# Paired attribute products in the edge messages, slots numbered before the target records, expert scale vectors loaded with the weights

## The chip, the cores and the metric

The kernel runs on one core of one Trainium2 chip. The metric is the time on the device of one execution, in microseconds (us). TensorE is PE in the rows, its weight loads are PEld, VectorE is DVE, ScalarE is ACT, GpSimd is POOL, and SyncE (SP) only issues transfers.

## The reference

The input is 3125 nodes with 256 features, 53125 directed edges (25000 pairs both ways and the self loops) and 64 attributes for each edge. Four blocks follow each other, each added to x after a layer norm:

```python
x = x + _L0_gnn_ref(_layernorm(x), ...)   # messages over edges, then a GRU cell
x = x + _L0_ffn_ref(_layernorm(x), ...)   # 8 experts, the best 2 for each node
x = x + _L1_gnn_ref(_layernorm(x), ...)   # attention over edges
x = x + _L1_ffn_ref(_layernorm(x), ...)   # shared MLP and 4 small experts
```

The change touches the first two. The first computes for each edge (row, col)

```python
edge_in = concat([h[row], h[col], edge_attr])
msg = relu(edge_in @ W1.T + b1) @ W2.T + b2
agg = segment_sum(msg, row, num_segments=N)
```

and feeds a GRU cell with the sums. The second picks two of eight experts for each node by a softmax, and computes for each of them

```python
xe = xn * ln_g[e] + ln_b[e]
y  = gelu(xe @ W1[e] + b1[e]) @ W2[e] + b2[e]
```

and the weighted sum of the two answers.

## The kernel before

The program is a row of blocks. A block is closed by a barrier of all engines; inside it, several functions are written side by side and each engine runs its parts of them one after the other, in the order in which `build` calls the functions.

**Edge messages** (`message_phase`, line 418). The edges have been sorted by tile of 125 row nodes into 440 blocks of 128 edges (EB). Attributes and two index words of two neighbouring blocks are fetched together (`load`). For each block POOL gathers the 256 features of the column nodes from a table (L456), DVE makes the one-hot matrix of the row nodes (L474), ACT narrows it to bf16 (L500), and TensorE does this, in three stages that lie some blocks apart:

- `turn` (L526, L528): transposes the one-hot matrix, and for every even block also the attributes of the two blocks, in one 128x128 transpose (64 attributes of the one block in partitions 0 to 63, those of the other in 64 to 127);
- `sum_up` (L534, L536): the attribute product, f32, 256 columns, into a bank of `p_pre`, and on top of it three bf16 products with the one-hot matrix, which pick the row nodes' parts;
- `segment` (L544): after DVE has added the gathered rows (`add`, L482) and ACT has applied relu (L513), the f32 product that sums the messages by row node, which DVE adds to the accumulator (`take`, L490).

The attribute product of a block has 64 useful rows only. Its left side `attrT` holds both blocks' attributes in 128 partitions, and the weights `w` exist twice, `w[:, 0, :]` with zeros in the lower 64 partitions and `w[:, 1, :]` with zeros in the upper 64, so that each block's product is one over all 128 rows:

```python
nc.tensor.matmul(p_pre[b % 2][:, 0:D], attrT[b // 2 % 2][:, :], w[:, b % 2, :], start=True, stop=False)
```

`pipelined` (line 41) sets the order: in step s each engine runs its stages for blocks s minus the lag, here segment (7), sum_up (4), turn (2) on TensorE. The first and the last steps are written out; what lies between is a hardware loop whose body holds U = 20 blocks.

**GRU** (`gru_phase`, line 571). Among its products are two with 12 rows, L613, between ones with 128 rows (L612); L602 is a transpose with 12 columns as output partitions. `hidden_gates` has products with 2 rows (L1741) between ones with 128 (L1740).

**Routing** (a block of `build` with six functions): `route_tokens` picks the experts on DVE, with the expert numbers ready at L1887; `load_experts` issues 16 MB of expert weights from SP; `scatter_records` with the name `se_` sends 32 transfers of records that a later phase needs from POOL (L275); `place_tokens` first numbers spare slots on POOL (the iota of L1920), which DVE waits for at L1928 before it works out each token's slot (ready at L1959); `send_tokens` writes 50 tiles of tokens to their slots from POOL (L734); `shift_biases` is 128 small products on TensorE (L754), which wait for all weights.

**Experts** (`expert_phase`, line 765). 56 blocks of 128 tokens: transpose (L817), copy (L849), the weights times the scale vector `gain` on DVE (L870), first product (L827), gelu (L856), second product (L837), and the addition of the output bias `b2s` on DVE (L878). Its SP queue issues `gain` (L790), `b2s`, 1 MB (L791), and then the token loads (L797); DVE waits for both of the first two before anything.

## Time and profile before

| | |
|---|---|
| three runs | 2802.02, 2803.00, 2808.74 us, median 2803.0 |
| profiled execution, time on the device | 2804.74 us |
| its span, first to last instruction | 2802.9 us |
| mean granted TensorE clock, share of full speed | 0.847 |
| busy over the span: TensorE, weight loads, DVE, ACT, POOL | 76%, 57%, 60%, 37%, 66% |
| edge messages, first to last instruction of TensorE | 607 to 1224 us |
| GRU | 1228 to 1352 us |
| routing and placing | 1353 to 1480 us |
| experts | 1480 to 1972 us |

Phases follow each other with barriers, so the busy shares of the whole span say little; each phase has its own limit. The profiled execution is 1.7 us above the median of the runs.

### The profile page before, as it was taken

The numbers are of one execution on the slowest core, as the hardware profiler recorded it, in microseconds if no ns is written. First come the engines' busy times: TensorE is split into PE (matmuls) and PEld (weight loads), VectorE is DVE, ScalarE is ACT, GpSimd is POOL, SyncE is SP. The second block draws the span as 40 slices with busy tenths as digits, with TensorE's granted clock in tenths as the row PEclk, the third lists the DMA queues.
The fourth block names the chain that finished last, engine by engine and source line by source line (L and its number), as shares of the span: only waits on it lengthen the run. The fifth ranks groups of instructions, "written<-read, shape, count | busy, mean of one in ns | idle before, by whom it ended". The sixth has DMA issues, their size and how long they took to land. (4 is left out here: it accounts for less than half of the span.)

```text
span 2802.9 us, 52549 instructions
## 1 busy us (share of the span) xinstructions
PE 2132.6 (76%) x10419; PEld 1588.5 (57%) x10420; DVE 1671.4 (60%) x5478; ACT 1050.9 (37%) x3540; POOL 1845.6 (66%) x1991
## 2 busy tenths in 40 slices
PE   1007699739999999979677999996577666676787
PEld 0003233228888888854576999994355555555455
DVE  8827881037777777758601222225588888887556
ACT  0002011126666666633202333335444444444432
POOL 3767777767766666647566777776577777776420
PEclk9559555569999999989657999997788999988899
DMA  7343444435544444553631111114444444447000
GB/s 263 69 102 90 81 92 88 95 71 131 129 118 119 117 118 118 115 154 101 252 92 45 37 36 38 36 34 117 99 104 106 105 105 105 105 104 121 1 15 32
DMA packets 396567, 270.62 MB, mean 97 GB/s; under 512 B 306059, under 2 KB 344537, under 8 KB 395458
## 3 DMA queue, kind: packets, MB, share of 16 engines
q0 software_dynamic: 74816, 146.67, 20.4%
q1 hardware_dynamic: 308508, 98.71, 14.8%
q10 hardware_dynamic: 13158, 24.28, 2.7%
q8 instruction: 32, 0.52, 0.1%
q14 instruction: 53, 0.43, 0.1%
HBM read 198.32 MB, written 70.55 MB: 96 GB/s over the span
## 5 line engine op out<-in xcount | busy, mean ns | idle before, releaser
L925 POOL DMA_INDIRECT sb_a_got<-scratch_table,sb_a_rec x464 | 448.7, 967 | 159.1 <-issue 111.5
L456 POOL DMA_INDIRECT sb_m_got<-scratch_b_table,sb_m_tail x440 | 416.3, 946 | 195.0 <-issue 113.6
L1478 POOL DMA_INDIRECT scratch_recs<-sb_rec,sb_ss_pos x384 | 370.7, 965 | 132.9 <-issue 123.7
L1044 PE MATMUL ps_a_po<-sb_a_got,sb_a_probT 128*125 128x258 f32 x928 | 297.3, 449 | 169.4 <-issue 129.2
L275 POOL DMA_INDIRECT scratch_recs<-sb_sd_rec,sb_sd_pos x304 | 303.1, 997 | 106.2 <-issue 90.7
L1044 PEld LDWEIGHTS ps_a_po<-sb_a_got,sb_a_probT 128*125 128x125 f32 x928 | 182.4, 219 | 221.2 <-issue 173.1
L544 PE MATMUL ps_m_seg<-sb_m_msg,sb_m_oh 128*125 128x257 f32 x880 | 285.8, 407 | 11.5 <-issue 11.2
L534 PE MATMUL ps_m_pre<-sb_w1c,sb_m_attrT 128*128 128x256 f32 x880 | 263.3, 381 | 0.4 <-ACT sb_m_ohT L508 0.4
L482 DVE TENSOR_TENSOR sb_m_msg<-ps_m_pre,sb_m_got 128x256 f32<-128x256 f32 x440 | 186.3, 423 | 96.5 <-PE ps_m_pre L536 91.0
L490 DVE TENSOR_TENSOR sb_acc<-sb_acc,ps_m_seg 125x257 f32 x440 | 186.0, 423 | 59.8 <-issue 34.9
L856 ACT ACTIVATE sb_e_hid<-ps_e_ph,sb_b1s 128x128 f32<-128x128 f32 x448 | 121.7, 382 | 266.3 <-PE ps_e_ph L827 266.2
L1009 ACT ACTIVATE sb_a_score<-sb_a_score,sb_a_top 125x256 f32<-125x256 f32 x232 | 117.8, 508 | 268.2 <-DVE sb_peak L978 195.7
L827 PEld LDWEIGHTS ps_e_ph<-sb_e_tokT,sb_e_wg 128*128 128x128 f32 x1792 | 213.7, 196 | 8.2 <-ACT sb_e_tokT L849 5.4
L827 PE MATMUL ps_e_ph<-sb_e_tokT,sb_e_wg 128*128 128x128 f32 x1792 | 214.2, 279 | 4.8 <-ACT sb_e_tokT L849 3.7
L536 PE MATMUL ps_m_pre<-sb_a,sb_m_ohT 125*128 x1320 | 217.5, 273 | 0.0
L878 DVE TENSOR_TENSOR sb_e_ans<-ps_e_py,sb_e_b 128x256 f32<-128x256 f32 x56 | 23.8, 424 | 312.1 <-PE ps_e_py L837 312.1
L837 PE MATMUL ps_e_py<-sb_w2s,sb_e_hid 128*128 x896 | 202.5, 379 | 0.0
L513 ACT ACTIVATE sb_m_msg<-sb_m_msg 128x256 f32<-128x256 f32 x440 | 185.3, 421 | 25.5 <-DVE sb_m_msg L482 24.3
L534 PEld LDWEIGHTS ps_m_pre<-sb_w1c,sb_m_attrT 128*128 128x128 f32 x880 | 167.7, 191 | 25.1 <-ACT sb_m_ohT L508 0.6
L837 PEld LDWEIGHTS ps_e_py<-sb_w2s,sb_e_hid 128*128 128x128 f32 x896 | 166.0, 190 | 20.3
L947 DVE TENSOR_SCALAR sb_a_mark<-sb_a_mark,sb_a_got 128x125 f32<-128x125 f32 x464 | 126.8, 331 | 82.5 <-DMA sb_a_got<-scratch_table,sb_a_rec 80.8
L536 PEld LDWEIGHTS ps_m_pre<-sb_a,sb_m_ohT 125*128 125x128 bf16 x1320 | 129.1, 98 | 70.1 <-issue 0.5
(367 smaller groups left out, 4405.8 us busy)
## 6 DMA issues: line engine op xcount, KB each, us to landing
scratch_recs<-sb_fs_blank SPq DMA_DIRECT2D x22, 660.0 KB, 9.9
sb_m_attr<-scratch_recs SPq DMA_DIRECT2D x220, 64.0 KB
sb_rec<-in_edge_attr SPq DMA_DIRECT2D x26, 512.0 KB
scratch_gates<-sb_hg_row ACTq DMA_DIRECT2D x25, 375.0 KB
sb_g_gate<-scratch_gates SPq DMA_DIRECT2D x25, 375.0 KB
sb_w1s<-in_L_ffn_W SPq DMA_DIRECT2D x8, 1024.0 KB, 13.1
sb_w2s<-in_L_ffn_W SPq DMA_DIRECT2D x8, 1024.0 KB, 11.3
sb_a_got<-scratch_table,sb_a_rec POOLq DMA_INDIRECT x464
```

The costliest lines, as they stand in the source:

```text
L275: nc.gpsimd.indirect_dma_start(out=recs, out_offset=bass.IndirectOffsetOnAxis(ap=pos[b][:, g:g + 1].bitcast(U32), axis=0), in_=rec[b][:, g ...
L456: nc.gpsimd.indirect_dma_start(out=got[b][:, :], out_offset=None, in_=b_table, in_offset=bass.IndirectOffsetOnAxis(ap=tail[b // 2][:, b % ...
L482: nc.vector.tensor_tensor(msg[b % 4][:, 0:D], p_pre[b % 2][:, 0:D], got[b][:, :], ALU.add).then_inc(added, 1)
L490: nc.vector.tensor_tensor(sums, sums, p_seg[b % 2][:, 0:D + 1], ALU.add).then_inc(taken, 1)
L534: nc.tensor.matmul(p_pre[b % 2][:, 0:D], attrT[b // 2 % 2][:, :], w[:, b % 2, :], start=True, stop=False)
L536: last = nc.tensor.matmul(p_pre[b % 2][:, 0:D], ohT[b % 4][:, :], tile_of(m.a, t)[:, i * D:(i + 1) * D], start=False, stop=(i == 2))
L544: nc.tensor.matmul(p_seg[b % 2][:, 0:D + 1], oh[b][:, :], msg[b % 4][:, :], start=True, stop=True).then_inc(summed, 1)
L827: last = nc.tensor.matmul(p_h[b][j // 4][:, (j % 4) * B:(j % 4 + 1) * B], wg[b][:, i, j * B:(j + 1) * B], tokT[b][:, i, :], start=(i == 0) ...
L837: last = nc.tensor.matmul(p_y[b][:, 0:D], hid[b][:, j, :], tile_of(w2s, e * 8 + j), start=(j == 0), stop=(j == 7))
L925: nc.gpsimd.indirect_dma_start(out=got[b][:, h, :], out_offset=None, in_=table, in_offset=bass.IndirectOffsetOnAxis(ap=rec[b][:, h, 1:2].b ...
L1044: last = nc.tensor.matmul(p_o[b % 2][:, 0:HC], probT[b % 4][:, h * T:(h + 1) * T], got[b][:, h, :], start=(h == 0), stop=(h == 1))
L1478: nc.gpsimd.indirect_dma_start(out=recs, out_offset=bass.IndirectOffsetOnAxis(ap=at.bitcast(U32), axis=0), in_=rec[b][:, g, :], in_offset= ...
```

## The change

Six edits:

- U, the number of blocks in the body of the message loop, is 24 in place of 20 (a multiple of 2, 3 and 4).
- `p_t` has one buffer in place of two and `p_pre` three in place of two; the phase still fills eight banks.
- In `sum_up` the attribute products of two neighbouring blocks stand together, ahead of the even block's three bf16 products. Each is over 64 rows only: rows 0 to 63 of `attrT` with rows 0 to 63 of `w[:, 0, :]`, then rows 64 to 127 of `attrT` with the same rows of `w[:, 1, :]`. The built program gives them tiles of 64x128 of the array, at rows 0 and 64; all others of this phase have 128x128.
- The iota of the slots moves from `place_tokens` to `load_experts`, which `build` calls before the `se_` scatter.
- `gain` becomes a tile of the surrounding scope and is loaded behind the expert weights, on the weights' semaphore; the three waits for the weights ask for 16 more.
- DVE no longer waits for `b2s` at the start of `expert_phase` but at each addition.

```diff
-U = 20
+U = 24
...
-        p_t = [a.ps(f"m_pt{b}", [B, 512]) for b in range(2)]
+        p_t = a.ps("m_pt", [B, 512])
...
-        p_pre = [a.ps(f"m_pre{b}", [B, 512]) for b in range(2)]
+        p_pre = [a.ps(f"m_pre{b}", [B, 512]) for b in range(3)]
...
             def sum_up(k, b, t):
                 q = U * k + b
                 pe.wait_ge(copied, q + 1)
-                after(pe, added, q - 1)
-                nc.tensor.matmul(p_pre[b % 2][:, 0:D], attrT[b // 2 % 2][:, :], w[:, b % 2, :], start=True, stop=False)
+                if b % 2 == 0:
+                    after(pe, added, q - 1)
+                    for h in range(2):
+                        half = slice(h * EA, (h + 1) * EA)
+                        nc.tensor.matmul(p_pre[(b + h) % 3][:, 0:D], attrT[b // 2 % 2][half, :], w[half, h, :],
+                                         start=True, stop=False)
                 for i in range(3):
-                    last = nc.tensor.matmul(p_pre[b % 2][:, 0:D], ohT[b % 4][:, :],
+                    last = nc.tensor.matmul(p_pre[b % 3][:, 0:D], ohT[b % 4][:, :],
                                             tile_of(m.a, t)[:, i * D:(i + 1) * D], start=False, stop=(i == 2))
                 last.then_inc(pre, 1)
...
-def load_experts(nc, m, w1, w2, ln_b, b1, shared=None):
+def load_experts(nc, m, w1, w2, ln_b, b1, ln_g, shared=None):
...
+        @block.gpsimd
+        def _(pool):
+            nc.gpsimd.iota(m.slot[:, :], pattern=[[B - T, 2 * NT]], base=MB * B - T, channel_multiplier=1).then_inc(m.spared, 1)
...
+            sp.dma_start(m.gain[:, :], ln_g).then_inc(m.weights_in, 16)
...
-            pe.wait_ge(m.weights_in, 32 * NEX)
+            pe.wait_ge(m.weights_in, 32 * NEX + 16)
...
-            sp.dma_start(gain[:, :], ln_g).then_inc(small_in, 16)
             sp.dma_start(b2s[:, :, :].rearrange("p e d -> p (e d)"), row_to_all(b2, B)).then_inc(small_in, 16)
...
-            dve.wait_ge(small_in, 32)
-            dve.wait_ge(m.weights_in, 32 * NEX)
+            dve.wait_ge(m.weights_in, 32 * NEX + 16)
...
                 dve.wait_ge(down, q + 1)
+                dve.wait_ge(small_in, 16)
                 after(dve, stored[b], 16 * k)
...
-        @block.gpsimd
-        def _(pool):
-            nc.gpsimd.iota(m.slot[:, :], pattern=[[B - T, 2 * NT]], base=MB * B - T, channel_multiplier=1).then_inc(spared, 1)
...
-            dve.wait_ge(spared, 1)
+            dve.wait_ge(m.spared, 1)
```

**TensorE in the message phase, before.** A name's number is its buffer; ISA rows set an address and are no matmul.

```order
L544 MATMUL ps_m_seg0<-sb_m_msg0,sb_m_oh8 125x257 [waits m_taken,m_relued]
L534 MATMUL ps_m_pre1<-sb_w1c,sb_m_attrT1 128x256 [waits m_added,m_copied]
L536 ISA
L536 MATMUL ps_m_pre1<-sb_a,sb_m_ohT3 128x256
...
L528 MATMUL ps_m_poh1<-sb_ident_b,sb_m_thin1 125x128 [waits m_copied,m_thinned]
L544 MATMUL ps_m_seg1<-sb_m_msg1,sb_m_oh9 125x257 [waits m_taken,m_relued]
L534 MATMUL ps_m_pre0<-sb_w1c,sb_m_attrT0 128x256 [waits m_added,m_copied]
L536 ISA
L536 MATMUL ps_m_pre0<-sb_a,sb_m_ohT0 128x256
```

Every block has one attribute product (L534), between the segment product of an older block and its own three bf16 products.

**TensorE at the same place, with the change.**

```order
L548 MATMUL ps_m_seg1<-sb_m_msg3,sb_m_oh11 125x257 [waits m_taken,m_relued]
L537 MATMUL ps_m_pre2<-sb_w1c,sb_m_attrT1 128x256 [waits m_added,m_copied]
L537 MATMUL ps_m_pre0<-sb_w1c,sb_m_attrT1 128x256
L540 ISA
L540 MATMUL ps_m_pre2<-sb_a,sb_m_ohT2 128x256
...
L526 MATMUL ps_m_pt<-sb_ident,sb_m_attr8 128x128 [waits m_rec_in8,m_copied,m_thinned]
L528 MATMUL ps_m_poh0<-sb_ident_b,sb_m_thin0 125x128
L548 MATMUL ps_m_seg0<-sb_m_msg0,sb_m_oh12 125x257 [waits m_taken,m_relued]
L540 ISA [waits m_copied]
L540 MATMUL ps_m_pre0<-sb_a,sb_m_ohT3 128x256
```

Two attribute products (L537) follow each other every second block, into two banks; the odd block goes from its segment product straight to its bf16 products.

**POOL in the routing block, before**, from the second half of the `se_` scatter (L275) to the tokens (L734).

```order
L275 DMA scratch_recs<-sb_se_rec,sb_se_pos 59808x2 [waits se_built]
L275 DMA scratch_recs<-sb_se_rec,sb_se_pos 59808x2 x15
L1918 UNCONDITIONAL_BRANCH [waits indirect37,indirect36]
L1920 IOTA sb_slot 128x50
L729 UNCONDITIONAL_BRANCH
L734 DMA scratch_tokens<-sb_xn,sb_slot 7424x256 [waits slotted,normed]
L734 DMA scratch_tokens<-sb_xn,sb_slot 7424x256 x49
```

**POOL in the same block, with the change.**

```order
L718 UNCONDITIONAL_BRANCH [waits barrier_Pool_Activation_PE_DVE_SP_gather]
L720 IOTA sb_slot 128x50
...
L275 DMA scratch_recs<-sb_se_rec,sb_se_pos 59808x2 [waits se_built]
L275 DMA scratch_recs<-sb_se_rec,sb_se_pos 59808x2 x15
L738 UNCONDITIONAL_BRANCH [waits indirect41,indirect40]
L743 DMA scratch_tokens<-sb_xn,sb_slot 7424x256 [waits slotted,normed]
```

The iota is now the first instruction of the block; the wait for the scatter's transfers (the two `indirect` semaphores) still stands ahead of the tokens.

## Rows read from the trace of the kernel before

**Rows 1.** Busy time by stretch, the message phase: us, then busy us of each engine, clock, DMA.

```profile
607.00:1224.30 617.30, 605.42 (x3740) 500.36 (x3740) 460.75 (x1323) 390.78 (x1538) 413.56 (x438) 1.00 0.50 117
```

**Rows 2.** Timeline of TensorE, two blocks of the messages: start, us busy, engine, line.

```profile
899.82 0.27 PE L526 MATMUL ps_m_pt<-sb_ident,sb_m_attr 128*128 128x128 f32 x1
899.93 0.22 PE L528 MATMUL ps_m_poh<-sb_ident_b,sb_m_thin 128*125 128x128 bf16 x1
899.99 0.65 PE L544 MATMUL ps_m_seg<-sb_m_msg,sb_m_oh 128*125 128x257 f32 x2
900.48 0.59 PE L534 MATMUL ps_m_pre<-sb_w1c,sb_m_attrT 128*128 128x256 f32 x2
900.91 0.49 PE L536 MATMUL ps_m_pre<-sb_a,sb_m_ohT 125*128 x3
...
902.54 0.27 PE L526 MATMUL ps_m_pt<-sb_ident,sb_m_attr 128*128 128x128 f32 x1
```

**Rows 3.** Groups by line, the gathers: xcount, busy us, mean ns; idle before and its releasers.

```profile
L456 POOL DMA_INDIRECT sb_m_got<-scratch_b_table,sb_m_tail x440 | 416.3, 946 | 195.0 <-issue 113.6 <-DVE sb_m_msg L482 45.2 <-DMA sb_m_attr<-scratch_recs 36.2
```

**Rows 4.** Timeline of TensorE, one tile of the GRU at full clock.

```profile
1254.40 0.32 PE L613 MATMUL ps_g_pn<-sb_fold_parts,sb_g_cT 12*125 12x256 bf16 x1
1254.65 0.43 PE L600 MATMUL ps_g_ps<-sb_ident,sb_acc 125*128 125x125 f32 x2
1255.01 0.22 PE L602 MATMUL ps_g_pc<-sb_ident_b,sb_g_count 125*12 125x125 bf16 x1
1255.16 1.98 PE L612 MATMUL ps_g_prz<-sb_fold,sb_g_sT 128*125 128x512 f32 x4
1257.07 0.42 PE L613 MATMUL ps_g_prz<-sb_fold_parts,sb_g_cT 12*125 12x512 bf16 x1
1257.43 1.13 PE L612 MATMUL ps_g_pn<-sb_fold,sb_g_sT 128*125 128x256 f32 x4
1258.49 0.32 PE L613 MATMUL ps_g_pn<-sb_fold_parts,sb_g_cT 12*125 12x256 bf16 x1
```

**Rows 5.** Timeline of TensorE, the hidden gates, at half clock.

```profile
422.13 2.07 PE L1740 MATMUL ps_hg_pt<-sb_fw_wih,sb_hg_hT 128*125 128x256 f32 x4
...
424.12 1.21 PE L1741 MATMUL ps_hg_pt<-sb_hg_rows,sb_ones 2*125 2x256 f32 x2
```

**Rows 6.** Waits of TensorE, 560 to 1240 us: total us, times, longest.

```profile
PE ps_m_seg L544 <- issue: 11.2, 20, 0.6
```

**Rows 7.** Timeline of ACT in the messages, the copy behind the transpose of 902.65.

```profile
903.07 0.27 ACT L508 COPY sb_m_ohT<-ps_m_poh 125x128 bf16<-125x128 bf16 x1
...
903.43 0.43 ACT L513 ACTIVATE sb_m_msg<-sb_m_msg 128x256 f32<-128x256 f32 x1
```

**Rows 8.** Timeline of the routing block, all engines.

```profile
1400.12 0.17 POOL L1920 IOTA sb_slot<- 128x50 int32 x1 [4.32 <-DMA scratch_recs<-sb_se_rec,sb_se_pos]
1400.35 0.06 DVE L1928 MEMSET sb_dm_cum<- 125x1 f32 x1 [9.43 <-POOL sb_slot L1920]
...
1403.64 54.75 PE L754 MATMUL ps_b_pb<-sb_b_shift,sb_w1s 128*128 128x1 f32 x256
...
1407.75 0.19 DVE L1959 CAST sb_slot<-sb_dm_posf 125x50 int32<-125x50 f32 x1
...
1408.73 0.98 POOL L734 DMA_INDIRECT scratch_tokens<-sb_xn,sb_slot  x1 [8.45 <-DVE sb_slot L1959]
...
1470.71 0.96 POOL L734 DMA_INDIRECT scratch_tokens<-sb_xn,sb_slot  x1 [0.30 <-issue]
```

**Rows 9.** Timeline of the start of the experts, all engines.

```profile
1480.25 0.34 SPq L790 DMA_DIRECT2D sb_e_gain<-in_ln_g_cols  x1
...
1486.04 2.18 DVE L870 TENSOR_SCALAR sb_e_wg<-sb_w1s,sb_e_gain 128x1024 f32 x3 [27.31 <-DMA sb_e_b<-in_b_row]
1486.58 0.37 ACT L849 COPY sb_e_tokT<-ps_e_pt 128x256 f32<-128x256 f32 x1 [95.52 <-PE ps_e_pt L817]
...
1487.70 0.55 PE L827 MATMUL ps_e_ph<-sb_e_tokT,sb_e_wg 128*128 128x128 f32 x1 [1.16 <-DVE sb_e_wg L870]
```

More of the change, by code:

```diff
@@ L481, in add @@
                 after(dve, summed, q - 3)
-                nc.vector.tensor_tensor(msg[b % 4][:, 0:D], p_pre[b % 2][:, 0:D], got[b][:, :], ALU.add).then_inc(added, 1)
+                nc.vector.tensor_tensor(msg[b % 4][:, 0:D], p_pre[b % 3][:, 0:D], got[b][:, :], ALU.add).then_inc(added, 1)
             def take(k, b, t):
@@ L506, in copy @@
                 if b % 2 == 0:
-                    nc.scalar.copy(attrT[b // 2 % 2][:, :], p_t[b // 2 % 2][:, 0:B])
+                    nc.scalar.copy(attrT[b // 2 % 2][:, :], p_t[:, 0:B])
                 nc.scalar.copy(ohT[b % 4][:, :], p_oh[b % 2][:, 0:B]).then_inc(copied, 1)
@@ L525, in turn @@
                     pe.wait_ge(rec_in[b // 2], 32 * (k + 1))
-                    nc.tensor.transpose(p_t[b // 2 % 2][:, 0:B], attr[b // 2][:, :, :].rearrange("p h a -> p (h a)"),
+                    nc.tensor.transpose(p_t[:, 0:B], attr[b // 2][:, :, :].rearrange("p h a -> p (h a)"),
                                         m.ident[:, :])
@@ L704, in normalize @@
         return normed
-def load_experts(nc, m, w1, w2, ln_b, b1, shared=None):
+def load_experts(nc, m, w1, w2, ln_b, b1, ln_g, shared=None):
     with phase(nc, shared) as a:
         m.shift = a.sb("b_shift", [B, NEX * 2])
-        m.small_in = a.sem("b_small")
+        m.small_in, m.spared = a.sem("b_small"), a.sem("spared")
         block = a.block()
+        @block.gpsimd
+        def _(pool):
+            nc.gpsimd.iota(m.slot[:, :], pattern=[[B - T, 2 * NT]], base=MB * B - T, channel_multiplier=1).then_inc(m.spared, 1)
         @block.sync
@@ L762, in _, with expert_phase @@
             nc.vector.tensor_tensor(m.b1s[:, :], p_b[:, 0:8 * NEX], m.b1s[:, :], ALU.add)
-def expert_phase(nc, m, tokens, answers, ln_g, b2, shared=None):
+def expert_phase(nc, m, tokens, answers, b2, shared=None):
     with phase(nc, shared) as a:
         w1s, w2s = m.w1s, m.w2s
-        gain = a.sb("e_gain", [B, NEX * 2])
-        b1s = m.b1s
+        gain, b1s = m.gain, m.b1s
         b2s = a.sb("e_b2", [B, NEX, D])
@@ L809, in _ @@
         def _(pe):
-            pe.wait_ge(m.weights_in, 32 * NEX)
+            pe.wait_ge(m.weights_in, 32 * NEX + 16)
             def turn(k, b):
@@ L1913, in place_tokens @@
         p_total = a.ps("dm_p_total", [B, 512])
-        counted, summed, bucketed, stored, chain, spared = (
-            a.sem("dm_" + s) for s in ("counted", "summed", "bucketed", "stored", "chain", "spared"))
+        counted, summed, bucketed, stored, chain = (
+            a.sem("dm_" + s) for s in ("counted", "summed", "bucketed", "stored", "chain"))
         block = a.block()
-        @block.gpsimd
-        def _(pool):
-            nc.gpsimd.iota(m.slot[:, :], pattern=[[B - T, 2 * NT]], base=MB * B - T, channel_multiplier=1).then_inc(spared, 1)
         @block.vector
@@ L2204, in build @@
             m.b1s = c.sb("b1s", [B, NEX * 8])
+            m.gain = c.sb("e_gain", [B, NEX * 2])
             m.w1s = c.sb("w1s", [B, NEX * 2, HID])
@@ L2212, in build @@
                     route_tokens(nc, m, io["L0_ffn_Wr"], io["L0_ffn_br"], side)
-                    load_experts(nc, m, io["L0_ffn_W1"], io["L0_ffn_W2"], io["ln_b_cols"], io["b1_cols"], side)
+                    load_experts(nc, m, io["L0_ffn_W1"], io["L0_ffn_W2"], io["ln_b_cols"], io["b1_cols"],
+                                 io["ln_g_cols"], side)
                     scatter_records(nc, m, "se_", io["recs2"], m.dst_pos, m.dst_local, m.src_i, None, side, EARLY,
@@ L2219, in build @@
             with phase(nc) as side:
-                expert_phase(nc, m, io["tokens"], io["answers"], io["ln_g_cols"], io["b2_row"], side)
+                expert_phase(nc, m, io["tokens"], io["answers"], io["b2_row"], side)
                 scatter_records(nc, m, "sd_", io["recs2"], m.dst_pos, m.dst_local, m.src_i, None, side, MIDDLE)
```

## The prediction, before the changed kernel ran

> **What bounds the kernel now.** I read the busy time by stretch first, to see which engine fills each phase that the change touches. In the message phase TensorE is busy 605 of 617 us at the full 2.4 GHz; DVE has 461, ACT 391 and POOL 414 [rows 1]. So TensorE sets the pace there, and the timeline shows how it is made up. From one attribute transpose to the next, that is for two blocks, it takes 2.72 us, all steps start to start: 0.11 to the one-hot transpose, 0.06 to the segment product, 0.49 to the attribute product, 0.43 to the bf16 products, then about 0.33 for these three [rows 2]. The attribute product is the 0.43, twice in a pair of blocks. It stands as two matmul records of 256 columns, each about 0.215 us. The bf16 products are 0.11 each.
>
> The routing block is ruled by POOL instead: it sends 50 tiles of tokens up to 1471.7 us, while the bias products of TensorE end at 1458.4. Ahead of that, DVE stood still for 9.43 us until POOL had numbered the slots, and POOL had numbered them only at 1400.1, behind its scatter [rows 8]. In the experts only the start is touched, where DVE waited for the output biases [rows 9].
>
> **The attribute products (the term that decides).** Per pair of blocks two products over 128 rows, 0.86 us, become two over 64 rows in different halves of the array. Two things change.
>
> *What may run beside each other.* A product is two records, each behind its own weight load, and records run in program order: lower half first and second, upper half first and second. Neighbours in different halves are only the second and the third. If these two run together and the others one by one, the pair needs three records' time, 0.645 us, and 0.215 us are saved. No row of this trace has two products in different halves; the bounds are nothing saved and half of 0.86, 0.43. I take 0.215, because the records of one product show as serial in every row of this phase.
>
> *What the change of shape costs.* The rows to look at are those where a product of few rows or columns stands between full ones. In a GRU tile at full clock [rows 4] there are six such changes from 1254.40 to 1258.49: out of L613 (12 rows), into L602 (12 columns), out of it, into L613, out of it, and into the next L613. The columns alone would take, with the durations of rows 2: 0.11 for the first L613, 0.22 for the two transposes, 0.06 for L602, 4 x 0.43 for L612 with 512 columns, 0.22 for L613 with 512, 4 x 0.215 for L612 with 256. That makes 3.19 us; the rows show 4.09. The 0.90 us left are 0.15 for each change. At half clock the same: four records of 256 columns would take 4 x 0.43 = 1.72, and 1.99 pass before the two-row product starts [rows 5], 0.27 for one change. In the message phase, where all tiles are full, no such gap stands between attribute product and bf16 products. The new pair of products enters the half-array shape and leaves it once, so 2 x 0.15 = 0.30 us. The lower bound is twice the cheapest change, out of L602 (0.15 less 0.06): 0.18. The upper one is a whole visit of L613: 1.06 less 0.86 before it and 0.25 less 0.11 in it, 0.34.
>
> The page "TensorEngine Tiling (Array Packing)" of the Trainium skill says under Key Properties that changing the tiling mode drains TensorE, while tiles of one mode work independently. The gaps of rows 4 agree. By its table under Theoretical Speedup, up to twofold for 64 rows, the sum would be that of the second rival below.
>
> Per pair this is -0.215 + 0.30 = +0.085, and with 220 pairs **+18.7 us**.
>
> **U = 24.** Steps are the same, in number too; the loop now turns 16 times in place of 20, and the rest is written out. TensorE sits idle at 20 loop ends for 11.2 us, 0.56 each [rows 6]. From the other side, 617.3 us less 220 x 2.72 leaves 18.9, at most 0.94 for each. I take 0.75: 4 x 0.75 = **-3.0 us**, between -2.2 and -3.8.
>
> **Buffers and waits in the phase.** Before an even block both versions wait for the addition of the block two before, which also frees the bank for its odd neighbour; the odd block's own wait goes. One `p_t` is enough, since a transpose into it already waits for the copy of the pair before. These cost nothing. POOL needs 946 ns and some 0.26 of issue for a gather [rows 3], 2.4 us for a pair, so it doesn't bind as long as TensorE needs over that. The three bf16 products of an odd block now follow its segment product directly; like the even ones they need only their own columns.
>
> **Slots first.** DVE loses its 9.43 us of waiting, so the slots are ready at 1407.94 - 9.43 = 1398.5. POOL is through with its scatter at 1400.1 [rows 8] and now finds them ready. The first token tile goes at about 1400.2 in place of 1408.7: **-8.5 us** (at least -7), as POOL's 50 tiles set the end of the block. They would then end near 1463.2. TensorE's bias products start once all weights, and now `gain`, are there; even if they start no earlier than now they end at 1458.4 and 4.8 us are left, against one more small load whose issue takes 0.34 us. The iota now stands ahead of the scatter and may make it 0.17 us later, which is within the bounds.
>
> **Scale vectors and output biases.** `gain` leaves the head of SP's queue (0.34 us), so biases and tokens land that much earlier. DVE can weigh at once instead of from 1486.04 to about 1487.5. What is late next is the copy of the tokens, which ended at 1486.95, now 1486.6; with the 0.2 us that lay between DVE's end and L827, the first product starts at 1486.8 in place of 1487.7: **-0.9 us** [rows 9], between 0 and -1.3. The token loads stay behind the 1 MB of biases, which is why it isn't 5 us. The wait at the addition (L878) comes long after they have landed and holds up nothing.
>
> **Sum.** 18.7 - 3.0 - 8.5 - 0.9 = +6.3 us on the profiled execution's 2804.7, so 2811.0. The median of the runs is 1.7 us lower: **2809 us**. Over the bounds of the terms this case spans 2782 to 2821 (0.18 or 0.34 us for the two changes of shape are -7.7 or +27.5). I count as no change what lies within 0.3% of 2803, 8.4 us, about what a measurement of this kernel can tell.
>
> **Rivals.** Without the attribute term the other parts give -12.4 us, or 2791.
>
> 1. *No overlap (slower).* The halves are used one after the other, and each visit still costs 0.30: +66 us, 2857. With a visit at 0.30 the sum passes +8.4 us as soon as less than 0.205 us is hidden, so a small shortfall is enough. For it: no row shows two products at once, and two f32 records of a product never overlap. Against: different rows, different banks.
> 2. *Full overlap.* Both records of the upper half run beside those of the lower: -0.43 + 0.30 = -0.13, x 220 = -29 us, 2762. Against it: records start in order, and the lower half's second one has to wait for its first. The page "TensorE: Matmul & The Clock Gate" of the Trainium skill, Part 3, has matmuls of different row groups start about 4 ns apart but keep their order; by that the third record joins the second, and my three records' time stands.
> 3. *No price for the shape.* Weight loads are hidden as elsewhere in this phase: -0.215 x 220 = -47 us, 2743. POOL would be nearly the bound, with TensorE at 2.5 us for a pair. Rows 4 and 5 speak against it.
> 4. *A new wait.* The work of a pair is now uneven: the odd step is shorter by 0.43 us. After a pair's one-hot transpose (0.11 behind 902.54) ACT's copy ends at 903.34 [rows 7]; TensorE then asks for it after 0.06, a segment product 0.49, bf16 0.33, transpose 0.06 and another segment product 0.49, 1.43 us behind the transpose's start. 0.69 of this is used now; with a relu (0.43) put ahead and some delay it could run over by 0.1 us: +22 us on the forecast, 2831.
> 5. *The shape does nothing*, neither overlap nor gap: 2791.
>
> **Chances.** Forecast 0.50, of which 0.10 below 2794.6, 0.24 within 0.3%, 0.16 above 2811.4. No overlap 0.17, full overlap 0.10, no price 0.10, new wait 0.08, nothing 0.05. Faster: 0.10 + 0.10 + 0.10 + 0.05 = 0.35. Same: 0.24. Slower: 0.16 + 0.17 + 0.08 = 0.41. The range reaches to the second rival and to the first, 2755 to 2860, and leaves out the third.
>
> **What would show it.** In the timeline of the messages a pair of blocks should take 2.80 us; the four records of L537 together about 0.65 from the first's stream to the end, with the third starting on the heels of the second, a gap of some 0.2 us ahead of the first weight load or the first record, and another ahead of L540. Four records 0.215 apart would be rival 1, two pairs together rival 2, no gaps rival 3, a wait of TensorE for `m_ohT` rival 4. The phase should last about 633 us in place of 617. The iota should stand ahead of the scatter, the first token tile come within 1 us of the scatter's landing, and the first product of the experts start 6.6 us after the phase's first transfer in place of 7.45. The forecast is wrong if a pair lies outside 2.68 to 2.85 us.

## The result, and the profile after

Four runs of the changed kernel took 2776.14 to 2782.56 us, median 2777.45; the kernel before, in four runs beside it, had a median of 2805.87. The ratio is 0.9891, with a 95% interval of 0.987 to 0.9911. So the change makes the kernel 1.1% faster; the medians lie 28.4 us apart. The profiled execution took 2777.93 us. The forecast was 2809, a little slower than the 2803 it started from, with a chance of 0.35 on faster. The measured time lies inside the wide range of 2755 to 2860, but it moved the other way, and the pair of blocks, which was to be between 2.68 and 2.85 us, took 2.59.

The head of the page after, and its busy shares:

```profile
span 2776.1 us, 52163 instructions
PE 2104.0 (76%) x10419; PEld 1467.4 (53%) x10420; DVE 1636.1 (59%) x5478; ACT 1046.9 (38%) x3540; POOL 1849.3 (67%) x1991
```

Busy time by stretch, the whole message phase and its inside (columns as in [rows 1]):

```profile
607.00:1224.00 617.00, 592.24 (x3785) 388.52 (x3786) 434.09 (x1347) 391.58 (x1554) 434.30 (x463) 0.99 0.54 131
620.00:1180.00 560.00, 547.86 (x3570) 363.01 (x3569) 402.57 (x1259) 368.00 (x1470) 403.38 (x427) 1.00 0.54 125
```

TensorE still fills the phase at its full clock. The first window now reaches into the GRU, since the last segment product starts at 1194.9 and no longer at 1223.9. One pair of blocks in the timeline of TensorE after, from one attribute transpose (L526) to the next:

```profile
902.02 0.27 PE L526 MATMUL ps_m_pt<-sb_ident,sb_m_attr 128*128 128x128 f32 x1
902.13 0.22 PE L528 MATMUL ps_m_poh<-sb_ident_b,sb_m_thin 128*125 128x128 bf16 x1
902.19 0.65 PE L548 MATMUL ps_m_seg<-sb_m_msg,sb_m_oh 128*125 128x257 f32 x2
902.67 0.49 PE L540 MATMUL ps_m_pre<-sb_a,sb_m_ohT 125*128 x3
903.00 0.22 PE L528 MATMUL ps_m_poh<-sb_ident_b,sb_m_thin 128*125 128x128 bf16 x1
903.07 0.65 PE L548 MATMUL ps_m_seg<-sb_m_msg,sb_m_oh 128*125 128x257 f32 x2
903.64 0.70 PE L537 MATMUL ps_m_pre<-sb_w1c,sb_m_attrT 64*128 64x256 f32 x4
904.28 0.50 PE L540 MATMUL ps_m_pre<-sb_a,sb_m_ohT 125*128 x3
904.62 0.27 PE L526 MATMUL ps_m_pt<-sb_ident,sb_m_attr 128*128 128x128 f32 x1
```

Read the starts, not the busy times, which overlap. The pair takes 2.60 us (2.593 as the mean of many), against 2.72 in [rows 2]. From the segment product to the attribute products it takes 0.57 where it took 0.49, from the four records of L537 to L540 it takes 0.64, and from there to the transpose 0.34 where it took 0.33. Two products of 0.43 each have become 0.64 together. Of this 0.43 is the stream of one product, and about 0.2 is part of the price of the shape. A stretch of 0.02 us at the start of such a group, TensorE and its weight loads, shows how:

```profile
901.05 0.19 PEld L537 LDWEIGHTS ps_m_pre<-sb_w1c,sb_m_attrT 64*128 64x128 f32 x2 [0.34 <-ACT sb_m_ohT L508]
901.05 0.49 PE L537 MATMUL ps_m_pre<-sb_w1c,sb_m_attrT 64*128 64x256 f32 x2
```

x2 is the point: two records, and two loads, are under way in the first moment, and the other two records come at 901.37. The rows don't name the buffer, but two records of one half never start together (e2 below), so each of these twos must be one of each half. The starts also show where the 0.30 of the shape lies, in three parts of about 0.10, each beside a plain distance of 0.215 between records: 0.31 from the segment product's second record (900.74) to the first two, 0.32 from these to the second two, and 0.31 from there to the bf16 products (901.68).

The ends of the loop, by contrast, gave nothing. The distance of the transposes over an end is 2.72 + 0.77 us in the kernel before (20 ends, 19 of them between 0.77 and 0.82) and 2.593 + 0.985 in the one after (16 ends, 15 of them 0.98 to 0.99). Added up that is 15.3 us before and 15.4 after. The wait that stands behind it, in the list of TensorE's waits after:

```profile
PE ps_m_seg L548 <- ACT sb_m_msg L513: 11.3, 15, 0.8
PEld ps_m_pre L537 <- ACT sb_m_ohT L508: 61.6, 183, 0.6
```

The first row answers to [rows 6]: 15 waits in place of 20, and still 11.3 us. The second is not a loss by waiting: ACT's copy had ended at 900.94 before the group of 901.05, and the distance of 0.31 is the same as on the way out, where nothing is waited for. The loads, which used to run ahead, now stand just before their products, and the 0.09 us that this leaves on the path is already counted in the 0.57.

The routing block after, timeline of all engines (answers to [rows 8]):

```profile
1326.92 0.17 POOL L720 IOTA sb_slot<- 128x50 int32 x1 [20.68 <-POOLq L135]
...
1369.42 0.97 POOL L275 DMA_INDIRECT scratch_recs<-sb_se_rec,sb_se_pos  x1 [0.31 <-issue]
...
1372.57 0.19 DVE L1962 CAST sb_slot<-sb_dm_posf 125x50 int32<-125x50 f32 x1
...
1375.76 0.96 POOL L743 DMA_INDIRECT scratch_tokens<-sb_xn,sb_slot  x1 [5.37 <-issue]
```

The iota stands at the head of the block, and DVE has the slots 3.0 us before POOL uses them. The first tokens go 48.9 us after the block's start, against 55.8 (1352.9 to 1408.7): 7.0 us earlier in place.

And the start of the experts (answers to [rows 9]):

```profile
1448.06 0.34 SPq L798 DMA_DIRECT2D sb_e_b<-in_b_row  x1
...
1448.66 2.76 DVE L876 TENSOR_SCALAR sb_e_wg<-sb_w1s,sb_e_gain 128x1024 f32 x4 [16.18 <-PEq L135]
...
1453.90 0.37 ACT L856 COPY sb_e_tokT<-ps_e_pt 128x256 f32<-128x256 f32 x1 [88.82 <-PE ps_e_pt L824]
1454.33 2.00 PEld L834 LDWEIGHTS ps_e_ph<-sb_e_tokT,sb_e_wg 128*128 128x128 f32 x9 [0.86 <-ACT sb_e_tokT L856]
```

DVE weighs at once, and the first product starts 6.3 us after the phase's first transfer, 7.45 before. Put beside each other, the two executions stand like this (start times in us):

| | before | after | difference |
|---|---|---|---|
| first attribute transpose | 606.9 | 606.3 | -0.6 |
| first transpose of the GRU (L600) | 1228.7 | 1199.6 | -29.0 |
| routing block | 1352.9 | 1326.9 | -26.0 |
| first tokens | 1408.7 | 1375.8 | -32.9 |
| last tokens | 1470.7 | 1438.1 | -32.6 |
| last transfer of the scatter under the experts | 1897.8 | 1867.2 | -30.6 |
| first gather of the attention | 1990.4 | 1960.6 | -29.8 |
| last gather of the attention | 2579.2 | 2551.1 | -28.1 |
| end of the span | 2802.9 | 2776.1 | -26.8 |

The message phase gives 28.4. The GRU is untouched, and took 3 us longer in this execution. The routing block gives 7 and the rest of the program takes 6 back, a little at a time. One thing that takes it back stands in POOL's transfers, which nobody edited. Per name, from the kernel before (min/median/max in ns, then first and last start):

```profile
L275 POOL DMA_INDIRECT scratch_recs<-sb_se_rec,sb_se_pos x32: 954/958/991, 1354.6 to 1394.8; - x32
L275 POOL DMA_INDIRECT scratch_recs<-sb_sd_rec,sb_sd_pos x304: 952/958/1457, 1481.6 to 1897.8; - x152
L925 POOL DMA_INDIRECT sb_a_got<-scratch_table,sb_a_rec x464: 942/946/1269, 1990.4 to 2579.2; - x155
```

and from the one after:

```profile
L275 POOL DMA_INDIRECT scratch_recs<-sb_se_rec,sb_se_pos x32: 963/968/1487, 1328.3 to 1369.4; - x32
L275 POOL DMA_INDIRECT scratch_recs<-sb_sd_rec,sb_sd_pos x304: 962/967/1482, 1449.5 to 1867.2; - x152
L932 POOL DMA_INDIRECT sb_a_got<-scratch_table,sb_a_rec x464: 949/953/1288, 1960.6 to 2551.1; - x155
```

Each is 7 to 10 ns longer, minimum and median alike, from the iota on; the gathers of the messages ahead of it stay at 946 in both kernels. The page "Perfetto Trace Analysis" of the Trainium skill, DMA Instruction — SWDGE (GPSIMD), says that such a row ends when the descriptors have been made, not when the data has moved. The trace agrees: the 32 transfers of the first row last 968 ns there and land 5.3 us after their issue at the earliest. So it is POOL's own work that got longer.

### The profile page after: what moved, and what is told of

It reads as the page before. It is cut to its first block and busy times, and to the rows that moved or that the text cites. A ratio compares the mean times of both kernels' runs of the same rounds, so it can differ in the third digit from the quotient of the medians.

```text
span 2776.1 us, 52163 instructions
## 1 busy us (share of the span) xinstructions
PE 2104.0 (76%) x10419; PEld 1467.4 (53%) x10420; DVE 1636.1 (59%) x5478; ACT 1046.9 (38%) x3540; POOL 1849.3 (67%) x1991
## 5 line engine op out<-in xcount | busy, mean ns | idle before, releaser
L275 POOL DMA_INDIRECT scratch_recs<-sb_sd_rec,sb_sd_pos x304 | 304.1, 1000 | 106.2 <-issue 90.7
L548 PE MATMUL ps_m_seg<-sb_m_msg,sb_m_oh 128*125 128x257 f32 x880 | 285.7, 407 | 12.2 <-ACT sb_m_msg L513 11.3
L863 ACT ACTIVATE sb_e_hid<-ps_e_ph,sb_b1s 128x128 f32<-128x128 f32 x448 | 121.9, 383 | 265.2 <-PE ps_e_ph L834 265.2
L540 PE MATMUL ps_m_pre<-sb_a,sb_m_ohT 125*128 x1320 | 219.4, 275 | 0.0
L540 PEld LDWEIGHTS ps_m_pre<-sb_a,sb_m_ohT 125*128 125x128 bf16 x1320 | 111.1, 98 | 111.6 <-issue 73.3
L500 ACT CAST sb_m_thin<-sb_m_oh 128x125 bf16<-128x125 f32 x440 | 135.0, 307 | 56.5 <-DMA scratch_gates<-sb_hg_row 54.6
L537 PE MATMUL ps_m_pre<-sb_w1c,sb_m_attrT 64*128 64x256 f32 x880 | 155.4, 430 | 0.4 <-ACT sb_m_ohT L508 0.4
```

The source lines that it names most:

```text
L275: nc.gpsimd.indirect_dma_start(out=recs, out_offset=bass.IndirectOffsetOnAxis(ap=pos[b][:, g:g + 1].bitcast(U32), axis=0), in_=rec[b][:, g ...
L540: last = nc.tensor.matmul(p_pre[b % 3][:, 0:D], ohT[b % 4][:, :], tile_of(m.a, t)[:, i * D:(i + 1) * D], start=False, stop=(i == 2))
L548: nc.tensor.matmul(p_seg[b % 2][:, 0:D + 1], oh[b][:, :], msg[b % 4][:, :], start=True, stop=True).then_inc(summed, 1)
```

## The experiments

Four questions were open. Do the halves run side by side, or is the gain from something else in the phase? What does the change of shape cost? Does it matter that the two products stand together? And where did the 7 us of the routing block go? Medians are of the runs named; "before" is always measured beside them on the same chip.

**e1, all parts but the halves.**

```diff
-                        half = slice(h * EA, (h + 1) * EA)
-                        nc.tensor.matmul(p_pre[(b + h) % 3][:, 0:D], attrT[b // 2 % 2][half, :], w[half, h, :],
+                        nc.tensor.matmul(p_pre[(b + h) % 3][:, 0:D], attrT[b // 2 % 2][:, :], w[:, h, :],
```

> The changed kernel with the two neighbouring attribute products over all 128 rows again (other half of the weights zero), still side by side, everything else as changed. Theory A (the two half-array products run fully beside each other, and the two changes of shape cost 0.30 us for a pair of blocks): a pair of blocks takes 2.72 us in place of 2.60, the message phase 26 us more, the kernel about 2803. Theory B (the gain of the phase comes from putting the two products next to each other, not from the rows): a pair stays at 2.60 us and the kernel at 2777.

2802.9 us (10 runs), 0.9989 of before, interval 0.9971 to 1.0007. Two rows of its TensorE timeline:

```profile
903.66 1.03 PE L536 MATMUL ps_m_pre<-sb_w1c,sb_m_attrT 128*128 128x256 f32 x4
904.52 0.49 PE L539 MATMUL ps_m_pre<-sb_a,sb_m_ohT 125*128 x3
```

0.86 from the four records to the bf16 products, 2.72 for a pair: standing together by itself is worth nothing. All the other edits together are worth some 3 us by the ratio, and can't be told from nothing. The halves carry the result.

**e2, both products in the same half.** The odd block uses the even block's attributes, so its messages are other ones.

```diff
-                        half = slice(h * EA, (h + 1) * EA)
-                        nc.tensor.matmul(p_pre[(b + h) % 3][:, 0:D], attrT[b // 2 % 2][half, :], w[half, h, :],
+                        half = slice(0, EA)
+                        nc.tensor.matmul(p_pre[(b + h) % 3][:, 0:D], attrT[b // 2 % 2][half, :], w[half, 0, :],
```

> The changed kernel, but the second product of a pair takes rows 0 to 63 of both operands again, so the odd block gets the even block's attributes; the shape stays 64x128, and both lie in the same half. Theory A (full overlap of the two halves is worth 0.43 us, the visit costs 0.30): a pair takes 2.60 + 0.43 = 3.03 us and the phase 95 us more than the changed kernel's. Theory C (only one of the four records overlapped, and the visit costs 0.09): 2.60 + 0.215 = 2.82 us.

2866.1 us (one run). Its timeline of TensorE:

```profile
903.17 0.27 PE L526 MATMUL ps_m_pt<-sb_ident,sb_m_attr 128*128 128x128 f32 x1
...
904.79 1.13 PE L537 MATMUL ps_m_pre<-sb_w1c,sb_m_attrT 64*128 64x256 f32 x4
905.85 0.50 PE L540 MATMUL ps_m_pre<-sb_a,sb_m_ohT 125*128 x3
906.18 0.28 PE L526 MATMUL ps_m_pt<-sb_ident,sb_m_attr 128*128 128x128 f32 x1
```

The start of the group of 904.79, in a stretch of 0.03 us as above:

```profile
904.78 0.18 PEld L537 LDWEIGHTS ps_m_pre<-sb_w1c,sb_m_attrT 64*128 64x128 f32 x1 [0.34 <-ACT sb_m_ohT L508]
904.79 0.48 PE L537 MATMUL ps_m_pre<-sb_w1c,sb_m_attrT 64*128 64x256 f32 x1
```

One load and one record, not two. Same number of rows, same shape, same count of instructions; only the half differs. The four records take 1.06 in place of 0.64, and the pair 3.02 in place of 2.60. The 0.42 between them is the whole stream of one product. This pair is also 0.30 longer than that of e1, with nothing hidden: the price of two changes of shape, by itself. This is the kernel of the first rival, and it costs about what that rival said, 0.30 x 220 = 66 us: it took 63 us more than e1 on the same chip.

**e10 and e15, half-row products that stand apart.** Each of the two stands ahead of its own block's bf16 products, as in the kernel before. e15 is the same kernel on another chip.

```diff
-                if b % 2 == 0:
-                    after(pe, added, q - 1)
-                    for h in range(2):
-                        half = slice(h * EA, (h + 1) * EA)
-                        nc.tensor.matmul(p_pre[(b + h) % 3][:, 0:D], attrT[b // 2 % 2][half, :], w[half, h, :],
-                                         start=True, stop=False)
+                after(pe, added, q - 1)
+                h = b % 2
+                half = slice(h * EA, (h + 1) * EA)
+                nc.tensor.matmul(p_pre[b % 3][:, 0:D], attrT[b // 2 % 2][half, :], w[half, h, :],
+                                 start=True, stop=False)
```

> The changed kernel with each attribute product ahead of its own block's bf16 products again, still over its 64 rows: two visits of the half-array shape for a pair of blocks and no neighbour to run beside. Theory A (0.30 us for each visit): a pair takes 2.72 + 2 x 0.30 = 3.32 us, the phase about 745 us. Theory C (a visit costs 0.09): 2.90 us, the phase about 650.

> The kernel with the half-array products apart once more. If its half clock belongs to the program: 3548 us again, with the granted clock 0.50 through the whole message phase. If it was one execution's: the clock at 1.00, a pair of blocks between 2.90 and 3.32 us and a time of about 2880 to 2930.

3547.85 and 3539.51 us, 26% slower than before. Busy time by stretch of e10:

```profile
610.00:615.00 5.00, 3.25 (x11) 2.08 (x12) 4.36 (x11) 1.65 (x8) 3.78 (x5) 0.50 0.73 165
700.00:1700.00 1000.00, 1000.00 (x2766) 534.15 (x2767) 339.17 (x976) 281.91 (x1137) 307.81 (x326) 0.50 0.22 54
1900.00:1960.00 60.00, 60.00 (x167) 32.03 (x165) 20.07 (x56) 16.37 (x65) 0.00 (x0) 0.50 0.00 0
```

TensorE is busy without a gap, 1000 us of 1000 in the second row, and the granted clock stays at 0.50, the level of 1.2 GHz, from the phase's first product (611.3) to 1962.8, 0.4 us before its last; in e15 it stays there past the last. In the changed kernel the same columns read 0.91 in the stretch from 610 to 615 us and 1.00 (2.4 GHz) from 615 on. A pair takes 6.14 us (901.16 to 907.30). At full clock it would lie between 3.07, all of it halved, and 3.32, four changes at 0.15 on top of 2.72. By this estimate the cost of shapes alone would have made this kernel 77 to 132 us slower than before, not 740. Two runs on two chips gave the same, so it is a property of the program. What of it keeps the clock down these runs don't tell, and the cause is open: e2 has the same half-row products at full clock, but with two changes of shape in a pair and not four.

**e8, four blocks' products together.** Five banks for `p_pre`, one for all transposes with more buffers behind it, two more steps of lag, U = 20, and the iota at the program's start as in e5. The main lines:

```diff
-                pe.wait_ge(copied, q + 1)
-                if b % 2 == 0:
+                pe.wait_ge(copied, q + 3 if b % 4 == 0 else q + 1)
+                if b % 4 == 0:
                     after(pe, added, q - 1)
-                    for h in range(2):
+                    for i in range(4):
+                        h = i % 2
...
-            pipelined(pe, EB, [(7, segment), (4, sum_up, NT - 1), (2, turn)], U, m.src_tile)
+            pipelined(pe, EB, [(9, segment), (6, sum_up, NT - 1), (2, turn)], U, m.src_tile)
```

> Iota at the start of the program, U = 20, and the attribute products of four neighbouring blocks together (five banks for the sums, one for all transposes, three more steps of distance), so that TensorE enters the half-array shape once for four blocks. Theory A (a visit costs 0.30 us): four blocks take 5.20 - 0.30 = 4.90 us of TensorE, 33 us less over the phase, but POOL's gathers (1.24 us each) hold them at 4.98, so the phase lasts about 24 us less than the changed kernel's and the kernel takes some 2750. Rival (ACT, with one bank for the transposes, comes late for the short steps): a wait of TensorE for m_ohT or m_attrT, and nothing gained.

2813.64 us (10 runs), ratio 1.0013, 0.9989 to 1.0037: no gain over the kernel before, and 39.6 us more than e5, which ran on the same chip with the iota in the same place. Its timeline and its longest wait:

```profile
901.86 1.13 PE L540 MATMUL ps_m_pre<-sb_w1c,sb_m_attrT 64*128 64x256 f32 x8
902.93 0.50 PE L543 MATMUL ps_m_pre<-sb_a,sb_m_ohT 125*128 x3
...
906.84 1.13 PE L540 MATMUL ps_m_pre<-sb_w1c,sb_m_attrT 64*128 64x256 f32 x8
```

```profile
PE ps_m_seg L551 <- DVE sb_acc L492: 49.3, 21, 2.4
```

The mechanism held: eight records in 1.07 us, that is two full streams (0.86) and 0.2 of shape, and 4.98 us for four blocks against 5.19, 23 us for the phase. One visit saved would be 4.89; POOL's gathers start 1.25 us apart, 5.0 for four, so TensorE is here about at POOL's pace, as was expected. The deeper pipeline lost more than that at the ends of the loop: the four blocks over an end take 7.7 to 9.2 us in most cases. The phase lasts 630.4 us from its first transpose to its last segment product (605.0 to 1235.4), against 588.6 in the changed kernel (606.3 to 1194.9), 42 us more. Two parts can be named. The waits for DVE cost 49.3 us in all, 2.4 each, against 15.4 at the ends of the changed kernel, and the mean clock inside the phase fell to 0.97 (620 to 1180 us), 3% of 560 us or 17 more. The sum is -23 + 34 + 17 = +28; the other 14 are not accounted for.

**e9 and e13, a shorter loop body.** e9 is the changed kernel with U = 12; e13 has the iota ahead of everything as well (e5).

```diff
-U = 24
+U = 12
```

> The changed kernel with 12 blocks in the body of the message loop: 34 turns in place of 16, and half the buffers for gathered rows. If a loop end costs TensorE 0.75 us, as taken in the prediction, the phase lasts 13 to 14 us more than the changed kernel's (588.6 us from its first transpose to its last segment product), about 602. Rival (the smaller number of buffers makes POOL's gathers late): more than that, with waits of DVE for the gathers.

> Both versions that were faster than the changed kernel in one: iota at the start of the program and 12 blocks in the loop body. With 12 blocks a loop end costs TensorE 0.22 us (34 of them, 7.5 us) in place of 0.6 to 1.0 (16 of them, about 14), so the message phase ends 6 to 7 us earlier; the iota is worth 3 to 6. If both add up: about 2767, ratio to the kernel before 0.985. Rival (the 7 us of the phase are given back behind it): 2774, as with the iota alone.

e9: 2772.41 us (one run). A loop end in its timeline of TensorE, and one of the changed kernel:

```profile
916.04 0.22 PE L528 MATMUL ps_m_poh<-sb_ident_b,sb_m_thin 128*125 128x128 bf16 x1
916.28 0.69 PE L548 MATMUL ps_m_seg<-sb_m_msg,sb_m_oh 128*125 128x257 f32 x2
```

```profile
696.43 0.22 PE L528 MATMUL ps_m_poh<-sb_ident_b,sb_m_thin 128*125 128x128 bf16 x1
697.42 0.69 PE L548 MATMUL ps_m_seg<-sb_m_msg,sb_m_oh 128*125 128x257 f32 x2 [0.78 <-ACT sb_m_msg L513]
```

Between these two instructions 0.06 us pass inside a body. Over an end it is 0.24 with 12 blocks and 0.99 with 24. So 34 short ends cost 7 us where 16 long ones cost 15.4. e9's phase lasts 582.0 us, 6.6 less than the changed kernel's and not 13 more. At a pair of 2.72 us an end costs 0.77 with 20 blocks (before) and 0.89 with 24 (e1). With 24 blocks it also falls as the pair grows longer: 0.98 to 1.05 at 2.59 us (the changed kernel and its like), 0.89 at 2.72, 0.56 at 3.02 (e2). e13 has the shortest time of all kernels here: median 2765.37 (2762.17 to 2777.16, six runs), ratio 0.9853, 0.9832 to 0.9875, an interval that still touches the changed kernel's.

**e3, e5, e12 and e11, where the slots are numbered.** e3 puts the iota back behind the scatter; e5 and e12 put it into the setup at the program's start; e11 is the changed kernel once more, beside e12.

```diff
-        @block.gpsimd
-        def _(pool):
-            nc.gpsimd.iota(m.slot[:, :], pattern=[[B - T, 2 * NT]], base=MB * B - T, channel_multiplier=1).then_inc(m.spared, 1)
```

> The changed kernel with the iota of the slots back behind the scatter. Theory A (the early iota is worth what the first token tile gained in the profile, 7 us from the start of the block): 2784, and the first tile of tokens 55.8 us after the start of the block in place of 48.9. Rival (the end of that block isn't set by the tokens): 2777.

> The changed kernel with the iota of the slots among the three iotas at the very start of the program. In the three profiles with the iota at the head of the routing block every later transfer of POOL takes 7 to 10 ns more (967 in place of 959, gathers 953 in place of 946); in the two with the iota behind the scatter none does. Theory P (it is the iota's place ahead of the scatter that slows what follows, whatever it is for): at the start of the program the later transfers are back at 959 and 946 ns, the tokens still start early, and the kernel gains the 7 us that the changed kernel lost again: about 2770. Rival Q (any iota ahead of a scatter slows all that follows): all scatters from the first on take 967 ns, and the kernel is slower than 2777.

> The changed kernel once more, beside the next one on the same chip. About 0.989 of the kernel before; transfers of POOL behind the routing block's start at 967 ns again, gathers of the attention at 953, if their slowing belongs to the program and not to the run.

> The kernel with the iota at the start of the program once more. If the early tokens are kept and POOL's transfers stay at 959 and 946 ns: 3 to 6 us below the changed kernel, 0.987 of the kernel before.

| | runs | median us | ratio | interval | iota |
|---|---|---|---|---|---|
| e3 | 4 | 2777.32 | 0.9884 | 0.9854 to 0.9914 | behind the scatter |
| e11 | 6 | 2777.28 | 0.9885 | 0.986 to 0.991 | head of the block |
| e5 | 4 | 2774.06 | 0.9863 | 0.9832 to 0.9894 | program's start |
| e12 | 6 | 2774.31 | 0.9883 | 0.9858 to 0.9908 | program's start |

None of these can be told from another by its time, and e5 did not reach the 2770 that was expected. One reason: from the GRU's first transpose to the routing block, which no edit touches, the traces of this document take 121.9 to 134.1 us. The traces show more: e3's first tokens go 56.0 us after the block's start, as before the change. In e5 they go 47.3 us after the scatter's first transfer (47.4 in the changed kernel), and the transfers stay short:

```profile
L276 POOL DMA_INDIRECT scratch_recs<-sb_se_rec,sb_se_pos x32: 954/959/1465, 1334.7 to 1375.6; - x32
L276 POOL DMA_INDIRECT scratch_recs<-sb_sd_rec,sb_sd_pos x304: 954/959/1464, 1455.4 to 1872.1; - x152
```

What this is worth can be read from the stretch between the scatter's first transfer and the attention's last gather, which leaves the GRU out:

| iota | transfers | traces | stretch, us | median |
|---|---|---|---|---|
| behind the scatter | short | before, e3, e14 | 1224.7 to 1227.3 | 1225.3 |
| head of the block | longer | changed, e1, e2, e4, e9, e10, e11, e15 | 1218.8 to 1225.2 | 1222.9 |
| program's start | short | e5, e8, e12, e13 | 1215.9 to 1219.9 | 1218.8 |

So the tokens' 7 us do arrive at the end of the attention, 6.5 of them, where the transfers stay short; the longer transfers take some 4 of them back. These are profiled executions, three to eight of a kind, and the ranges of the last two rows overlap at one trace.

**e6, e7 and e14, what makes the transfers longer.** e6 is e3 with an iota into an unused tile at the head of the block, e7 the changed kernel with one more behind the scatter, e14 e6 with a memset in place of the first iota.

```diff
+            nc.gpsimd.iota(dummy[:, :], pattern=[[B - T, 2 * NT]], base=MB * B - T, channel_multiplier=1)
```

> The kernel with the slots numbered late (e3), with one more iota of the same size, into a tile that nobody reads, at the head of the routing block, where the changed kernel has its own. Theory P1 (an iota there slows what follows): scatters se_ and sd_ at 967 ns, gathers of the attention at 953. Theory P2 (the absence of an iota between scatter and tokens is what slows): they stay at 959 and 946.

> The changed kernel (iota early) with one more iota of the same size, into a tile that nobody reads, between scatter and tokens. Theory P1: se_ and sd_ at 967, gathers at 953, as in the changed kernel. Theory P2: se_ at 967, but tokens and sd_ back at 959 and gathers at 946.

> As e6 (slots numbered late, one more POOL instruction for a tile nobody reads at the head of the routing block), but a memset in place of the iota. Theory P3 (it is the iota that slows what follows): se_ and sd_ at 959 ns. Theory P4 (it is the additional piece of POOL's program ahead of the scatter, whatever is in it): se_ at 967 or more, as in e6.

One run each, read for the durations (2775.95, 2782.61 and 2787.87 us). Of e6:

```profile
L275 POOL DMA_INDIRECT scratch_recs<-sb_se_rec,sb_se_pos x32: 963/968/1012, 1322.7 to 1363.3; - x32
L744 POOL DMA_INDIRECT scratch_tokens<-sb_xn,sb_slot x50: 967/972/982, 1377.5 to 1440.0; - x50
L933 POOL DMA_INDIRECT sb_a_got<-scratch_table,sb_a_rec x464: 942/947/1270, 1962.5 to 2551.3; - x155
```

and of e14:

```profile
L275 POOL DMA_INDIRECT scratch_recs<-sb_se_rec,sb_se_pos x32: 955/959/1067, 1336.2 to 1376.6; - x32
L744 POOL DMA_INDIRECT scratch_tokens<-sb_xn,sb_slot x50: 957/961/979, 1390.8 to 1452.9; - x50
```

An iota at the head of the block makes the transfers behind it longer, even if nobody reads its result; a memset in the same place doesn't, nor does an iota behind the scatter (e3: 959, 960) or in the setup. e7 is like e6: 968 and 971 up to the experts, 947 in the attention. So the lengthening of the attention's gathers (953 in the changed kernel and in e11) goes away with a second iota in between, a pattern that neither of the two theories had. The durations repeat: all eight traces of the second row of the table above have 967 or 968 ns for the first scatter, all seven of the other rows 958 to 960, so it isn't chance. Why an iota does it is not settled; that its place in the program's code matters is a guess that no run here tested.

**e4, gain and output biases waited for as before.**

```diff
-            dve.wait_ge(m.weights_in, 32 * NEX + 16)
+            dve.wait_ge(small_in, 32)
+            dve.wait_ge(m.weights_in, 32 * NEX)
...
-                dve.wait_ge(small_in, 16)
```

> The changed kernel with the scale vectors loaded at the head of the expert phase and DVE waiting there for both loads, as before. Theory A (the expert phase ends with POOL's 304 scatters, 8.5 us behind the last of them, in both kernels): the first product starts some 0.9 us later and the kernel stays within 0.5 us of 2777. Rival (my prediction's step): 0.9 us slower or more, 2778.4.

2775.84 us (4 runs), ratio 0.9873, 0.984 to 0.9906: not to be told from the changed kernel, though its first product does start 0.9 us later (7.2 us after the phase's first transfer, 6.3 in the changed kernel). What ends the phase is POOL's scatter: the next phase's first gather comes 10.2 us after the scatter's last transfer starts, in the kernel before (1897.8, 1908.0) as in the one after (1867.2, 1877.4), though the last answer on DVE moved against it by 4.6 us (4.7 behind it before, 0.1 after).

## Why the prediction was wrong

The step that failed is the first half of the attribute term: **what may run beside each other**. It took the four records to start in program order one behind the other, and so saw only the second and the third overlap, 0.215 us. They run in twos, one of each half, and the whole 0.43 of one product is hidden. The size of the other half was right: two changes of shape were priced at 0.30, and a pair came out at 2.593 = 2.72 - 0.43 + 0.30 to within 0.01; e2, without any overlap, shows the same 0.30 alone. Its place was not: two gaps were expected, and a third of it lies between the first and the second records. Nor does the second source, 0.27 for one change at half clock, fit: at half clock e10's pair is 6.15 - 2 x 2.72 = 0.71 above, 0.18 for each of four. So the sign turned on one number: +0.085 a pair was forecast, -0.127 came, 28 us faster for 220 pairs and not 19 slower. That is the second rival, and it had a chance of 0.10 only.

What spoke against it was a reading that the profile did not force. That the two records of one product show as serial says what happens within the same rows, as e2 shows again. It was carried over to records in different halves, of which there was no row. The page "TensorE: Matmul & The Clock Gate" of the Trainium skill, Part 3, has products in different row groups under way together, each starting about 4 ns behind the one before, and here both of a two start within the 0.02 us of the stretch shown. The prediction took from it that the order is kept, and let the order of the two records within a product stand in the way. Rows and e2 decide for the side by side: 0.64 for four records against 1.06. The page "TensorEngine Tiling (Array Packing)", under Theoretical Speedup, puts up to twofold on 64 rows. The stream of the two products came to exactly that, 0.43 from 0.86, and net of the change of shape it is 0.73 from 0.86.

Point by point for the rest:

- *U = 24*, -3.0 forecast, 0 measured. The count of ends fell from 20 to 16, but the price of one was taken as fixed at 0.75. It grew from 0.77 to 0.985, part of it with the body's length (0.77 at 20, 0.89 at 24 in e1) and the rest with the quicker pair (e2, at 3.02 us, has 0.56).
- *Slots first*, -8.5 forecast, -7.0 at the place. Two things were left out: POOL's wait behind the scatter is 5.4 us if a transfer follows and 4.3 to 4.7 if an iota does, and each transfer got longer. The step had no account at all of what came after, where the same lengthening, 304 x 9 ns and 464 x 7 ns, makes 6 us; some 4 of them lie on the path by the table of stretches. The time of e3, which is without this edit, is the same, but with an interval of 8 us either way it can't decide.
- *Gain and biases*, -0.9 forecast. The first product did come 1.2 us earlier relative to the phase's first transfer. It is off the path, as POOL's scatter under the experts ends last. The step asked what was late next at the start of the phase, and not at its end.
- *Rival 4*, a wait of TensorE for `m_ohT`: the loads wait 61.6 us in all, but no wait of that length stands ahead of the products, and a pair is at its sum. *Rival 3*, no price for the shape, falls by e2. *Rival 1* is e2 itself.
- The sum of the small terms, -12.4, came to about -3 (e1, with an interval from -8 to +2). That is most of why the second rival's 2762 is 15 us below the measured time though its mechanism is the one that ran; another 3 us are the kernel before, 2805.9 beside the change and 2803.0 in the forecast.

## What to carry to other kernels

Two products that need half the array's rows each are worth a pair of tiles in different halves if they stand together: here 0.43 of 0.86 us was hidden and 0.30 paid for entering and leaving the shape, so the gain is thin, grows with the number of such products in one group, and turns into a loss when they stand apart. A gain ahead of the step that binds a phase must be followed to the end of the program, and a loop's end must be priced at the body's length that it will have. Where nothing in the trace shows two instructions of a new kind side by side, bound the overlap from both sides and let each bound carry a chance of its own, as a rule for records of one tile says nothing of two.

## What the runs showed that was not expected

- Half-row products that stand apart kept TensorE at 1.2 GHz for some 1350 us of unbroken work, in two of two runs; the same products in pairs ran at 2.4 GHz. The cause is open.
- An iota of 0.17 us on POOL at the head of a block lengthened the indirect transfers behind it by 7 to 10 ns, some 900 of them; a memset in the same place did not.
- The end of a hardware loop cost 0.20 us with 12 blocks in the body and 0.98 to 1.05 with 24, at the same length of a pair; with 24 blocks and a slower pair it cost 0.56.
